# Where a tile's maximum is transposed: first and last tile of a fused attention and ternary feed-forward kernel

## The diff under test

For the first tile, the transposition of the maximum and the broadcast of the scales now stand between the two units of tile 1 that are computed ahead; before, both units stood first. For tiles 1 to 6 the order of TensorE's instructions stays as it was. For the last tile, the transposition moves from in front of step 57 of the second product to behind step 63, directly ahead of the broadcast.

```diff
-BHEAD = (44,64)
+BHEAD = 44
 BMAX = 57
-BCAST = 64
...
             f1_rows(1)
             f1_unit(1, 0)
-            f1_unit(1, 1)
             t.wait_ge(xqT_ev, 2 * NTK)
             t.wait_ge(f1r_ev, 2)
             max_transpose(0)
             scale_bcast(0)
+            f1_unit(1, 1)
             t.wait_ge(cs_ev, 2)
             for i in range(1, NTL + 1):
...
-                    for k in range(2):
-                        if i + 1 < NTL and b == BHEAD[k]:
-                            f1_unit(i + 1, k)
-                    if i < NTL and b == BMAX:
+                    if i + 1 < NTL and b == BHEAD:
+                        f1_unit(i + 1, 0)
+                    if i < NTL - 1 and b == BMAX:
                         max_transpose(i)
-                    if i < NTL and b == BCAST:
-                        scale_bcast(i)
                     f2_second(j, b)
-                if i < NTL and BMAX == 2 * HC:
+                if i == NTL - 1:
                     max_transpose(i)
-                if i < NTL and BCAST == 2 * HC:
+                if i < NTL:
                     scale_bcast(i)
-                for k in range(2):
-                    if i + 1 < NTL and 2 * HC == BHEAD[k]:
-                        f1_unit(i + 1, k)
+                if i + 1 < NTL:
+                    f1_unit(i + 1, 1)
```

## What the kernel has to compute

```python
def act_quant(x):
    scale = 127.0 / jnp.clip(jnp.max(jnp.abs(x), axis=-1, keepdims=True), 1e-05)
    return jnp.clip(jnp.round(x * scale), -128, 127) / scale

# x: (16, 2048, 1024), attention with residual and two layernorms came before
h = bit_linear(x, w1)                      # 1024 -> 4096, ternary weights
h = depthwise_conv1d(h.transpose(0, 2, 1), conv_w, conv_b)   # 3 taps along the sequence
h = silu(h.transpose(0, 2, 1))
y = bit_linear(h, w2)                      # 4096 -> 1024, quantises h first
out = layernorm(x + y)
```

## The kernel as it stood

| what | value |
|---|---|
| time, median of 3 | 1748.17 us (1617.05 to 1770.68) |
| profiled execution, its own time | 1615.16 us |
| its span on the slowest core | 1613.6 us |
| TensorE matmul busy | 1397.1 us (87%) |
| VectorE busy | 1275.2 us (79%) |
| ScalarE busy | 1081.2 us (67%) |
| chain that ended last | PE 60%, DVE 13%, issue 9%, ACT 7% |
| first and second product (L595, L620) | 483.5 and 470.2 us |

### One profiled run, no edit

The page is one execution under the profiler, slowest core; times in us unless marked ns, Lnnn a source line. Parts: engine busy times, 40 slices in busy tenths (PEclk is TensorE's granted clock), DMA queues, the critical chain, the costliest instruction groups (busy, mean ns, idle before and its releaser), DMA issues.

```text
span 1613.6 us, 22984 instructions; the slowest of 8 cores (1602.6 to 1613.6 us)
## 1 busy us (share of the span) xinstructions
PE 1397.1 (87%) x6731; PEld 674.3 (42%) x6830; DVE 1275.2 (79%) x1582; ACT 1081.2 (67%) x1532; POOL 287.4 (18%) x577
## 2 busy tenths in 40 slices
PE   1788988988786666669999999989999999999987
PEld 0332333433343344434444444446744444444443
DVE  0351399878898889888998988988988988988951
ACT  0451178768888777757768767857867867866752
POOL 3000033334333342200100100100201100110021
PEclk9998899999999887789999999999999999999999
DMA  9986478856667864330111111111111120100111
GB/s 154 210 226 210 133 234 257 265 153 196 203 218 238 242 180 136 77 86 1 40 46 53 53 34 53 53 42 44 54 34 53 53 59 27 53 27 27 53 53 66
DMA packets 65837, 177.35 MB, mean 110 GB/s; under 512 B 4752, under 2 KB 29488, under 8 KB 61616
## 3 DMA queue, kind: packets, MB, share of 16 engines
q1 hardware_dynamic: 39984, 138.11, 28.1%
q0 software_dynamic: 4480, 12.58, 4.9%
q10 hardware_dynamic: 21248, 25.17, 4.4%
HBM read 146.47 MB, written 41.96 MB: 117 GB/s over the span
## 4 chain that ended last, share of the span: by engine, by line
PE 60%; DVE 13%; issue 9%; ACT 7%; DMA 4%; DVEq 3%; POOLq 3%; POOL 0%; ACTq 0%; SPq 0%
PE psy L620 23%; PE psc L595 22%; PE psc L709 7%; PE psy L694 2%; DVE hb L942 2%; PE psy L750 2%; PE psy L720 2%; DMA wks<-wk 2%; DVE hb L935 2%; DVEq L904 1%; DMA sta<-w1T 1%; DVE wt L892 1%; DVE ub L930 1%; DVE xt L894 1%; DVE rb L1027 1%
## 5 line engine op out<-in xcount | busy, mean ns | idle before, releaser
L595 PE MATMUL psc<-xqF,tw 128*128 128x512 bf16 (+1 forms) x2502 | 483.5, 347 | 50.3 <-DVE ub L930 46.6
L620 PE MATMUL psy<-tw,hq 128*128 128x512 fp8e4 x2048 | 470.2, 382 | 0.8 <-ACT hq L1333 0.8
L595 PEld LDWEIGHTS psc<-xqF,tw 128*128 128x128 fp8e4 x2560 | 256.4, 101 | 269.6 <-issue 62.0
L620 PEld LDWEIGHTS psy<-tw,hq 128*128 128x128 f16 x2048 | 201.6, 98 | 240.3 <-issue 9.7
L709 PE MATMUL psc<-xT,GT 128*128 128x512 bf16 x992 | 240.5, 403 | 64.6 <-ACT junk L1204 36.6
L1284 ACT ACTIVATE hb<-ub,cbcol,cws 128x512 f32<-128x512 f32 x256 | 197.2, 805 | 8.6 <-ACT ub L1262 0.4
L930 DVE TENSOR_TENSOR ub<-psc,f1bc 128x1024 f32<-128x1024 f32 (+1 forms) x160 | 161.5, 1010 | 48.9 <-PE psc L595 43.6
L1297 ACT ACTIVATE hb<-hb 128x1024 f32<-128x1024 f32 x120 | 126.6, 1055 | 102.6 <-DVE hb L942 102.0
L942 DVE SCALAR_TENSOR_TENSOR hb<-ub,cws,hb 128x512 f32<-128x512 f32 x256 | 183.1, 747 | 3.3
L709 PEld LDWEIGHTS psc<-xT,GT 128*128 128x128 bf16 x1024 | 103.0, 103 | 195.8 <-issue 94.6
L935 DVE SCALAR_TENSOR_TENSOR hb<-ub,cws,hb 128x512 f32<-128x512 f32 x256 | 182.4, 745 | 0.0
(11 more groups left out here) (118 smaller groups left out, 1341.1 us busy)
## 6 DMA issues: line engine op xcount, KB each, us to landing
sta<-w1T SPq DMA_DIRECT2D x24, 1024.0 KB, 7.5
sta<-w2T SPq DMA_DIRECT2D x24, 1024.0 KB, 8.1
xt<-x_tm SPq DMA_DIRECT2D x32, 512.0 KB, 5.8
x1s<-wt ACTq DMA_DIRECT2D x32, 512.0 KB, 4.2
rb<-x1s SPq DMA_DIRECT2D x32, 512.0 KB, 3.6
y<-rb SPq DMA_DIRECT2D x32, 512.0 KB, 2.6
xT<-x_fm POOLq DMA_DIRECT2D x16, 512.0 KB, 54.3
stb<-w1T SPq DMA_DIRECT2D x8, 1024.0 KB, 11.3
```

The source lines that it names most:

```text
L595: mm = t.matmul(psp[n % 2][:, a * 512:a * 512 + w], tw1[:, dc * H + c * 128:dc * H + c * 128 + 128], xqF[:, base:base + w], start=(dc == 0 ...
L620: return t.matmul(bank[:], hq[:, c * TT + sq * 128:c * TT + sq * 128 + 128], tw2[:, c * D + h * DH:c * D + (h + 1) * DH], start=False, sto ...
```

## Forecast, written ahead of the run

At two places the chain of transposition, reduction, broadcast and copy was taken to bound the kernel, with TensorE waiting for scales. 1615.2 - 1.8 - 2.3 gave about 1611 us; 1612 was said, as some saving may be absorbed; range 1606 to 1765 us.

## Timing with the edit

Run time stayed within half a per cent, down by 0.23%.

Median 1613.59 us over 11 runs (1611.42 to 1614.34), against 1617.51 us for the kernel before in the same comparison. The ratio is 0.9977, with a 95% interval of 0.9967 to 0.9986: 3.7 us less, between 2.3 and 5.3 us. The ratios here leave out disturbed runs, such as those of the kernel before that reached 1771 us. The profiled execution after took 1614.14 us, its span on the slowest core is 1612.6 us.

What follows compares the result with a forecast made beforehand.

Steps and rivals of the forecast that it cites:

- the change acts at two places: First and last tile, each once in the run; everything between keeps its order; 1612 us forecast in all.
- upper end of 1765 us: Top of the forecast range, set to cover the earlier kernel's repeated times of 1617 to 1771 us, not the change.
- First tile, predicted 1.5 to 2 us: First tile: transposition no longer behind the second unit, which fills a wait before the second product; 1.5 to 2 us saved.
- the date of the first scaling: First tile: transposition starts at about 713.3 instead of 715.6 us, scaling with the new scales about 2 us earlier.
- Last tile, predicted 2 to 2.5 us: Last tile: 14 matmuls fill the 4.6 us wait before the transposition, so the scaling comes 2 to 2.5 us earlier.
- the last product follows on it directly: Last tile: the last product comes straight after the scaling, itself expected 2 to 2.5 us earlier.
- The chain up to it: Last tile: scaling 5.6 us plus 1 us for the slower transposition after its start, instead of 8.7 us.
- its strongest way to a slower kernel: Start of both second products: shorter work between waits keeps TensorE's clock low, about 3 us each, near 1618 us; no own chance.

## Afterwards

### Why the total came out as predicted, and the split did not

The main cause: at the first tile TensorE waited less (3.7 us instead of 5.0) and opened the second product at full clock (1.00 instead of 0.52 over its first 6 us), at the price of 1.7 us in the unit of 16 matmuls that now stands in front of it. With that half of the change alone, the stretch from the first tile's closing maximum to the end of the kernel (median of the 8 cores) went from 902.4 to 899.5 us, of the 899.25 us that the whole change reaches; with the last tile's half alone it was 902.15 us. The medians of the profiled cores show this; the time of repeated runs shows the first half (ratio 0.9981, 0.9970 to 0.9992) and can't tell the second from nothing (1.0008, 0.9978 to 1.0038).

**That the change acts at two places and that the total is small: right.** The forecast was 1612 us, some 3 us under the profiled run before; measured were 1613.59 us against 1617.51 us, ratio 0.9977 (0.9967 to 0.9986). The forecast's upper end of 1765 us was far too wide for what followed: 11 runs lay between 1611.42 and 1614.34 us.

**First tile, predicted 1.5 to 2 us: the mechanism was half of it, the size too small.** The prediction counted the date of the first scaling, about 2 us earlier, and that was exact: 10.15 us from the beginning of the stretch before, 8.2 us after. But the second product doesn't start earlier in the changed kernel (11.7 and 11.9 us from there), since the moved unit stands ahead of it. What counts is TensorE's ledger, because for the first 20 us from the opening on it is busy without a gap in both kernels. Before, it waited 2.3 us for the scales and 2.7 us for the first quantised chunks, and then the product ran for 6.0 us at a granted clock of 0.52, which is 0.48 x 6.0 = 2.9 us lost: 7.9 us. After, it waited 1.4 us for the maximum and 2.3 us for the scales, and lost 0.33 x 5.1 = 1.7 us in the moved unit: 5.3 us. The difference, 2.6 us, is what the stretch up to the last tile's maximum became shorter by (822.8 to 820.2 us). So about half of it is a shorter wait and half is the clock. Three runs carry this. Matmuls without a use in the waits of the old order, which left the scaling late, gave a stretch of 820.55 us, with the clock at 1.00. Placing the unit ahead of the broadcast made the scaling 0.85 us later than in the changed kernel, and the stretch was 820.05 us; the ledger on one of its cores, waits of 1.4 and 2.7 us and 0.23 x 6.0 = 1.4 us of clock, gives 5.5 us and so 820.4 us, where that core had 820.2 us. Filling the changed kernel's waits removed the unit's 1.6 us of half rate and gave 818.7 us.

**Last tile, predicted 2 to 2.5 us: wrong, measured 0.15 to 0.25 us.** The step that failed is "the last product follows on it directly", with no price for the rate at which it follows. The chain up to it went as forecast: the 14 matmuls filled the wait, and the last product opened 8.8 us after the last maximum's start instead of 11.3 us, 2.5 us earlier. In the old order these matmuls, although slow, kept TensorE busy, together with transposition and broadcast, from 1534.9 to 1542.8 us; the broadcast ran in 1.02 us, and behind the next wait the product opened at 1.00. In the new one it had 1.1 us of transposition between waits of 1.6 and 2.2 us, then on seven of eight cores a broadcast at half rate (2.04 us), then a wait of 2.5 us, and the product opened at a clock of 0.59 over 4.6 us, with 13 matmuls done where there had been 22. From its opening to the end the kernel took 70.2 us, before 68.3 us: of 2.5 us, 1.9 were given back with the whole change, and 2.3 with this half alone. With 24 matmuls without a use in these waits the clock stayed at 1.00, the product opened another 1.0 us earlier and took 68.35 us from its opening, and the part behind the last maximum fell from 79.0 to 76.2 us. This is the loss that the prediction had named as its strongest way to a slower kernel, about 3 us at each place; it came true at the last tile with two thirds of that size, and cancelled most of what was gained there. At the first tile the product opened at 1.00, and the low rate fell on the moved unit instead, for 1.7 us.

**Where the totals meet.** The sum of the prediction was 1.8 + 2.3 = 4.1 us, the runs show 2.9 + 0.25 = 3.15 us (902.4 - 899.25). One half came out 1.1 us larger than said and the other 2.05 us smaller, so half of the second miss was hidden by the first. That the total lay near the forecast is luck, and doesn't show that the steps were right.

The rows on the clock agree with the Trainium skill, "TensorE: Matmul & The Clock Gate", section "What's actually happening": the array runs at one of two rates, 1.2 or 2.4 GHz, by how busy it has lately been. The granted clock was 0.50 where it was low and 1.00 where it was high, and the moved unit's 16 matmuls took 3.65 us at the higher one, and 5.2 us where they began at the lower.

What stays open: 0.4 us of the first half's 2.9 us came behind the last tile's maximum (79.6 to 79.2 us), where that half changes nothing. It came ahead of the last product's opening, where the 14 matmuls behind the last transposition took 5.1 to 5.3 us on the cores of the kernel before and 4.6 to 5.3 us on those with the first half alone; from the opening on both took 68.3 us. Why the rate rose earlier there no run settles. On single cores the part behind the last maximum takes 79.0 to 79.8 us for one and the same program, so it may be chance. So the last half's 0.15 to 0.25 us is no larger than what such differences can make.

### What to carry to other kernels

Where TensorE is busy without a gap behind a wait, as here, price a reordering by its ledger, the time that it waits plus half of the time that it runs at half rate, and not by how much earlier another engine's next step starts. A few slow matmuls between two waits can be worth their time: here 14 of them took 5.2 us, and the product behind them opened at 1.00, without them at 0.59. Before moving such work away, look at the granted clock in the first 5 us behind the last wait. Real work that is due anyway, as the unit here, is the best filling, and idle matmuls are a cheap test of what filling would bring.

### What the runs showed of the hardware

Useless matmuls shortened the profiled stretches at both places: 24 of them by 2.8 us behind the last tile's maximum, 18 of them by 2.25 us between the first and the last tile's maximum in the old order. The times of repeated runs scatter too much to show either by itself.

The clock fell without any long wait: waits of 1.6 and 2.2 us with 1.1 us of work between them stood before a broadcast at half rate on seven of eight cores at the last tile; on the eighth it ran in 1.10 us behind the same waits, and the product behind it opened at the low rate all the same. Whether the clock fell wasn't the same on all cores for one program. With the first tile's half alone the moved unit ran at 1.00 on cores 3 and 4, and the granted clock was 0.59 to 0.72 over 3.5 us around its start on the six others. The wait for the scales was 2.3 us on all eight; the wait for the maximum before it was 1.06 us on the two and 1.19 to 1.65 us on the six. The two opened the second product 1.6 us earlier. At the fourth tile, behind one and the same wait of 2.9 us, cores of this execution took 4.1, 5.6 or 7.0 us for the same transposition and 14 matmuls. So a difference of 1.6 or 3.2 us between two cores of one run says nothing of the code. In the versions with the first tile's waits filled, all eight cores opened the second product at 1.00.
